# Attention value products with the values as the stationary operand, in four column groups

**Profile.** How to read it: one execution, slowest core, us unless ns; L and a number is a source line. 1 busy time by engine, 2 the same in 40 slices (tenths; PEclk the granted TensorE clock), 3 DMA queues, 4 the chain that set the end, 5 groups by cost and what they waited for, 6 DMA issues and landing times.

```text
span 2987.8 us, 54969 instructions
## 1 busy us (share of the span) xinstructions
PE 2715.6 (91%) x22016; PEld 1816.9 (61%) x22016; DVE 1903.4 (64%) x4021; ACT 1845.0 (62%) x2879; POOL 382.7 (13%) x424
## 2 busy tenths in 40 slices
PE   4899979998999999999999999999999998998888
PEld 2556646655665666566756665566657665663665
DVE  5687746677767565756576656665666666656664
ACT  3766756655666666656565666576667656665734
POOL 4666630000010001000100000000100010010000
PEclk8999989999999999999999999999999999999999
DMA  2010125433332212222222222222222122110002
GB/s 70 17 29 15 57 99 207 170 138 111 116 124 76 77 64 98 81 77 72 83 83 80 75 73 97 81 72 72 91 87 77 56 87 70 57 63 23 26 24 80
DMA packets 59612, 235.86 MB, mean 79 GB/s; under 512 B 6696, under 2 KB 25184, under 8 KB 40800
## 3 DMA queue, kind: packets, MB, share of 16 engines
q1 hardware_dynamic: 57824, 228.14, 21.9%
q0 software_dynamic: 1536, 4.20, 0.5%
HBM read 200.57 MB, written 31.72 MB: 78 GB/s over the span
## 4 chain that ended last, share of the span: by engine, by line
PE 52%; DVE 16%; ACT 11%; issue 4%; POOL 2%; DMA 0%; ACTq 0%; DVEq 0%; SPq 0%
PE up L2406 16%; PE c_down L2421 14%; PE up L2153 8%; ACT g L1668 3%; PE c_down L2478 2%; DVE c_lo L2058 2%; PE c_front L2162 2%; DVE c_mx L1922 1%; PE c_front L2175 1%; PE c_front L2288 1%; DVE c_room L1840 1%; PE c_front L2153 1%; PE c_front L2292 1%; POOL c_xlo L1476 1%; ACT L1668 1%
## 5 line engine op out<-in xcount | busy, mean ns | idle before, releaser
L2058 DVE TENSOR_TENSOR c_lo<-g,c_hi 128x512 bf16<-128x512 f32 x720 | 484.6, 690 | 313.7 <-ACT c_hi L1670 296.7
L1668 ACT ACTIVATE g<-up,b 128x512 f32<-128x512 f32 x508 | 347.9, 685 | 499.8 <-PE up L2406 484.3
L1670 ACT ACTIVATE c_hi<-g 128x512 bf16<-128x512 f32 x688 | 433.1, 630 | 25.1 <-PEq L139 3.5
L2406 PE MATMUL up<-xT,c_ring 128*128 128x512 bf16 x1536 | 370.4, 379 | 7.1 <-ACT g L1668 6.9
L2406 PE MATMUL up<-xT,ring 128*128 128x512 bf16 x1506 | 367.4, 382 | 6.7 <-DVE g L2037 6.0
L2421 PE MATMUL c_down<-ring,c_hi 128*128 128x256 bf16 x2048 | 351.9, 274 | 13.6 <-DVE c_lo L2058 6.7
L2421 PE MATMUL c_down<-c_ring,c_hi 128*128 128x256 bf16 x2048 | 349.6, 274 | 7.6 <-DVE c_lo L2058 7.5
L2421 PE MATMUL c_down<-ring,c_lo 128*128 128x256 bf16 x1024 | 280.9, 274 | 0.0
L2421 PE MATMUL c_down<-c_ring,c_lo 128*128 128x256 bf16 x1024 | 280.6, 274 | 0.0
L1476 POOL TENSOR_TENSOR c_xlo<-room,c_xhi 128x512 bf16<-128x512 f32 x48 | 55.8, 1176 | 1513.9 <-ACT c_xhi L1516 1513.9
L2421 PEld LDWEIGHTS c_down<-ring,c_hi 128*128 128x128 bf16 x2048 | 197.4, 98 | 79.2 <-issue 12.6
(11 more groups left out here) (394 smaller groups left out, 5691.3 us busy)
## 6 DMA issues: line engine op xcount, KB each, us to landing
ring<-kept_dense SPq DMA_DIRECT2D x56, 1024.0 KB, 4.8
c_ring<-kept_dense SPq DMA_DIRECT2D x56, 1024.0 KB, 4.8
c_ring<-kept_experts SPq DMA_DIRECT2D x57, 512.0 KB, 3.3
room<-in_WB SPq DMA_DIRECT2D x16, 1024.0 KB, 6.9
c_ring<-kept_experts SPq DMA_DIRECT2D x23, 384.0 KB, 3.4
kept_dense<-ring SPq DMA_DIRECT2D x8, 1024.0 KB, 4.8
kept_dense<-c_ring SPq DMA_DIRECT2D x8, 1024.0 KB, 4.8
c_ring<-in_WC SPq DMA_DIRECT2D x9, 512.0 KB, 4.5
```

Of the source, the lines that this page charges most:

```text
L1668: act.activation(g[:, h % 4, :], ub[n % 2][:, :], ACT.Gelu, bias=bias).then_inc(g_ready.sem, 1)
L1670: act.activation(hi14[:, a, :], g[:, h % 4, :], ACT.Copy).then_inc(hi_ready.sem, 1)
L2058: dve.tensor_tensor(lo14[:, a, :], g[:, h % 4, :], hi14[:, a, :], ALU.subtract).then_inc(lo_ready.sem, 1)
L2406: last = pe.matmul(ub[n % 2][:, :], r[:, wp, o + q * P:o + (q + 1) * P], xT[:, xp, q, :], start=(m == 0 and q == 0), stop=(m == 2 and q == ...
```

**Timings so far.**

- median of 3 runs: 2986.19 us (2985.88 to 2988.89)
- span of the profiled execution: 2987.8 us
- TensorE products busy: 2715.6 us (91%), 22016 of them
- weight loads busy: 1816.9 us (61%)
- VectorE busy: 1903.4 us (64%)
- ScalarE busy: 1845.0 us (62%)
- GpSimd busy: 382.7 us (13%)
- chain that ended last, by engine: PE 52%, DVE 16%, ACT 11%, issue 4%, POOL 2%
- mean granted TensorE clock: 0.984

**Task.**

```python
# layer 1, second half; x is 16 x 256 x 256 (batch, tokens, width), HEADS = 16, HD = 16
h = _rms(x, n1_w)
heads = lambda w_: (h @ w_.T).reshape(B, T, HEADS, HD).transpose(0, 2, 1, 3)
q = _rms(heads(wq), qn_w)
k = _rms(heads(wk), kn_w)
v = heads(wv)
scores = jnp.einsum('bhqd,bhkd->bhqk', q, k) * HD ** (-0.5)
causal = jnp.tril(jnp.ones((T, T), bool))
scores = jnp.where(causal[None, None], scores, -jnp.inf)
attn = jax.nn.softmax(scores, axis=-1)
ao = jnp.einsum('bhqk,bhkd->bhqd', attn, v).transpose(0, 2, 1, 3).reshape(B, T, C) @ wo.T
...
```

**Change tried.** The operands of the value product change places. Stationary is now a 128x32 tile of the values of one head: 16 value columns, the column of ones and 15 further columns, which are the next head's (zeros behind the last head), so `SPAN` is 32. Moving are the weights, 256 and 128 columns. The outputs of four heads stand in 32 partitions each of one bank, so a group fills one bank 128 x 256. ScalarE copies it to SBUF (`oT`, token `Vx`), and once per sequence TensorE transposes the four copies back in f32, two times four 128x128 blocks into the banks of the scores (token `B`), from where ScalarE copies to `ou` as before. VectorE waits for the whole former group before it writes the weights, and TensorE waits for `ou` at the third stack and not at the fourth.

```diff
@@ -878,9 +878,12 @@
         if q:
             tokens.append("V%d" % (n - 1))
         tokens += ["Wb%d" % n, "+3"]
+        if q:
+            tokens.append("Vx%d" % (n - 1))
     if b == 0:
         tokens[-1:-1] = ["K2"]
-    return " ".join(tokens + ["+2", "V%d" % (b * (HEADS // GROUP) + HEADS // GROUP - 1)])
+    last = b * (HEADS // GROUP) + HEADS // GROUP - 1
+    return " ".join(tokens + ["+2", "V%d" % last, "+1.3", "Vx%d" % last, "+1", "B%d" % b])
 
 
 def maxima_order(b):
@@ -1082,9 +1085,9 @@
 def phase_bc(nc, c, out):
 
 
-    KF, KE, KR = 109, 17, TILES * SUB + 5 + 13 + 9 + 2 * sum(kind != "B" for kind, _ in FIRST_LOADS)
+    KF, KE, KR = 109, 17, TILES * SUB + 5 + 14 + 9 + 2 * sum(kind != "B" for kind, _ in FIRST_LOADS)
     PB = GROUP
-    VW = HD + 1
+    VW, SPAN = HD + 1, 2 * HD
     with ExitStack() as x:
         def sb(name, shape, dt=F32):
             return x.enter_context(nc.sbuf_tensor("c_" + name, shape, dt))
@@ -1124,7 +1127,9 @@
         T = reuse(5 * TT, 1).rearrange("p (k n) -> p k n", k=5)
         z = reuse(TT, 1)
         pp, av, bv = (sb(n, [P, SEQS, SEQ + 1]) for n in ("pp", "av", "bv"))
+        at_out = at[1] - TT
         qkr, qsq = (z, reuse(TT, 1), vv[:, 0, :], vv[:, 1, :]), reuse(TT, 1)
+        oT = room[1][:, at_out:at_out + 2 * TT].rearrange("p (g n) -> p g n", g=HEADS // GROUP)
         vl_late = (tr.rearrange("p k n -> p (k n)").bitcast(BF16)[:, GROUP * 3 * P:GROUP * 3 * P + 2 * D]
                    .rearrange("p (q h d) -> p q h d", q=2, h=HEADS))
         T_ = T.rearrange("p k n -> p (k n)")
@@ -1139,7 +1144,8 @@
         qs, ks = sb("qs", [P, HEADS, 64], BF16), sb("ks", [P, HEADS, 64], BF16)
         qT = kk.rearrange("p k n -> p (k n)").bitcast(BF16).rearrange("p (h n) -> p h n", h=HEADS // 2)
         kz = [sb(f"kz{j}", [P, HEADS // 2, SEQ], BF16) for j in range(2)]
-        vh, vl = sb("vh", [P, SUB, HEADS, VW], BF16), (sb("vl", [P, 2, HEADS, HD], BF16), vl_late)
+        v_ones, vl = sb("vh", [P, SUB, HEADS * VW + SPAN - VW], BF16), (sb("vl", [P, 2, HEADS, HD], BF16), vl_late)
+        vh = v_ones[:, :, 0:HEADS * VW].rearrange("p s (h d) -> p s h d", h=HEADS)
         mx, mr = sb("mx", [P, 2, HEADS]), sb("mr", [P, 2, HEADS])
         nstack, negT = sb("nstack", [P, 2, P], BF16), sb("negT", [P, SEQ], BF16)
         npart = nstack[:, :, 0:3 * HEADS].rearrange("p q (h a) -> p q h a", h=HEADS)
@@ -1191,7 +1197,9 @@
         qkT_ps, qkT_ready = count("qkT_ps", 2 * SUB), count("qkT_ready", 2 * SUB)
         S_ps, mx_ready = count("S_ps", 12 * SEQS), count("mx_ready", 12 * SEQS)
         np_ready, negT_ps, negT_ready = count("np_ready", SEQS), count("negT_ps", SEQS, 4), count("negT_ready", SEQS, 4)
-        P_ps, p_f, p_hi, pv_ps = (count(n, HEADS * SEQS) for n in ("P_ps", "p_f", "p_hi", "pv_ps"))
+        P_ps, p_f, p_hi = (count(n, HEADS * SEQS) for n in ("P_ps", "p_f", "p_hi"))
+        pv_ps, oT_ready = (count(n, HEADS // GROUP * SEQS) for n in ("pv_ps", "oT_ready"))
+        back_ps = count("back_ps", SEQS)
 
         p_lo = count("p_lo", SEQS * HEADS)
 
@@ -1614,11 +1622,19 @@
                             act.activation(pf[:, n % PB, :], fb[n % 2][:, 0:3 * P], ACT.Exp).then_inc(p_f.sem, 1)
                     return f
 
+                def output_rows(q):
+                    def f():
+                        act.wait_ge(pv_ps.sem, pv_ps.at(t, q + 1))
+                        act.activation(oT[:, q % (HEADS // GROUP), :], fb[2 + q % 2][:, 0:SEQ],
+                                       ACT.Copy).then_inc(oT_ready.sem, 1)
+                    return f
+
                 def output(b):
                     def f():
                         for q in range(2):
-                            act.wait_ge(pv_ps.sem, pv_ps.at(t, (b + 1) * HEADS))
-                            act.activation(ou[:, q, :, :], fb[2 + q][:, 0:HEADS * VW].rearrange("p (h d) -> p h d", h=HEADS),
+                            act.wait_ge(back_ps.sem, back_ps.at(t, b + 1))
+                            act.activation(ou[:, q, :, :],
+                                           fb[q][:, :].rearrange("p (h d) -> p h d", h=HEADS)[:, :, 0:VW],
                                            ACT.Copy).then_inc(ou_ready.sem, 1)
                     return f
 
@@ -1637,6 +1653,7 @@
                         **{"Qx%d" % s: qkv(s) for s in range(SUB)}, **{"Tx%d" % s: stacks(s) for s in range(SUB)},
                         "X": roots,
                         **{"Nx%d" % b: negated(b) for b in range(SEQS)}, **{"O%d" % b: output(b) for b in range(SEQS)},
+                        **{"Vx%d" % q: output_rows(q) for q in range(SEQS * HEADS // GROUP)},
                         **{"E%d" % q: weights(q) for q in range(SEQS * HEADS // GROUP)}}
 
             def dense(i, plan, before):
@@ -1761,7 +1778,7 @@
 
             def memsets():
                 for m, value in ((pp[:, :, 0:1], -1e38), (av[:, :, 0:1], 0.0), (bv[:, :, 0:1], 0.0),
-                                 (vh[:, :, :, HD:VW], 1.0), (qs[:, :, 3 * HD:], 0.0), (ks[:, :, 3 * HD:], 0.0),
+                                 (vh[:, :, :, HD:VW], 1.0), (v_ones[:, :, HEADS * VW:], 0.0), (qs[:, :, 3 * HD:], 0.0), (ks[:, :, 3 * HD:], 0.0),
                                  (below[:, :, :], 0.0), (nstack[:, :, :], 0.0), (kz[0][64:P, :, :], 0.0),
                                  (kz[1][0:64, :, :], 0.0)):
                     R.done(dve.memset(m, value))
@@ -1943,7 +1960,7 @@
                         for n in range(q * GROUP + half * 2, q * GROUP + half * 2 + 2):
                             dve.wait_ge(p_f.sem, p_f.at(t, n + 1))
                             if n >= PB:
-                                dve.wait_ge(pv_ps.sem, pv_ps.at(t, n - PB + 1))
+                                dve.wait_ge(pv_ps.sem, pv_ps.at(t, n // GROUP))
                             dve.tensor_copy(ph[:, n % PB, :], pf[:, n % PB, :]).then_inc(p_hi.sem, 1)
                         for n in range(q * GROUP + half * 2, q * GROUP + half * 2 + 2):
                             dve.wait_ge(p_hi.sem, p_hi.at(t, n + 1))
@@ -2239,8 +2256,6 @@
                             if j == 0 and s < 2:
                                 pe.wait_ge(v_hi.sem, v_hi.at(t))
                             if j == 0 and s == 2:
-                                pe.wait_ge(p_f.sem, p_f.at(t, HEADS))
-                            if j == 0 and s == 3:
                                 pe.wait_ge(ou_ready.sem, ou_ready.at(t, 2))
                             bank = stack_banks(s)[j][:, :].bitcast(BF16)
                             for h in range(HEADS // 2):
@@ -2299,27 +2314,37 @@
                             score(n)
                     return f
 
-                def value(n):
-                    b, h = divmod(n, HEADS)
-                    if h == 0:
-                        pe.wait_ge(v_lo.sem, v_lo.at(t, 2 * (n // HEADS + 1)))
-                    pe.wait_ge(p_hi.sem, p_hi.at(t, n + 1))
-                    pe.wait_ge(*low_of(t, n))
-                    for q, blocks in ((0, ((0, 0),)), (1, ((P, 0), (SEQ, 1)))):
-                        o = fb[2 + q][:, h * VW:(h + 1) * VW]
-                        for a, (lo, kt) in enumerate(blocks):
-                            last = a == len(blocks) - 1
-                            hi_, lo_ = ph[:, n % PB, lo:lo + P], pl[:, n % PB, lo:lo + P]
-                            pe.matmul(o, hi_, vh[:, 2 * b + kt, h, :], start=(a == 0), stop=False, skip_group_check=True)
-                            pe.matmul(o[:, 0:HD], hi_, vl[b][:, kt, h, :], start=False, stop=False,
-                                      skip_group_check=True)
-                            i = pe.matmul(o, lo_, vh[:, 2 * b + kt, h, :], start=False, stop=last, skip_group_check=True)
-                    i.then_inc(pv_ps.sem, 1)
-
                 def values(q):
-                    def f():
-                        for n in range(q * GROUP, (q + 1) * GROUP):
-                            value(n)
+
+                    def f():
+                        b, first = divmod(q * GROUP, HEADS)
+                        if first == 0:
+                            pe.wait_ge(v_lo.sem, v_lo.at(t, 2 * (b + 1)))
+                        pe.wait_ge(p_hi.sem, p_hi.at(t, (q + 1) * GROUP))
+                        if q >= 2:
+                            pe.wait_ge(oT_ready.sem, oT_ready.at(t, q - 1))
+                        pe.wait_ge(*low_of(t, (q + 1) * GROUP - 1))
+                        bank = fb[2 + q % 2]
+                        for m, (vp, xp) in enumerate(((0, ph), (1, ph), (0, pl))):
+                            for kt, (lo, w) in enumerate(((0, SEQ), (SEQ, P))):
+                                for j in range(GROUP):
+                                    h = first + j
+                                    v = vl[b][:, kt, h, :] if vp else v_ones[:, 2 * b + kt, h * VW:h * VW + SPAN]
+                                    i = pe.matmul(bank[j * SPAN:j * SPAN + (HD if vp else SPAN), SEQ - w:SEQ], v,
```

(17 more changed lines are left out.)

**Forecast.** TensorE was taken to bound the affected stretches: about 13 us saved on products against 14 us of transposes, about nil, plus about 8 us of waits and copies coming through, gave 2995 us, range 2979 to 3042.

**Effect.** Change in run time: +0.25%.

The changed kernel takes 2993.24 us (median of 8 runs, 2990.07 to 2996.38) against 2985.35 us before (8 runs): a ratio of 1.0025, 95% interval 1.0016 to 1.0035. It is slower by about 8 us, 0.25%. The forecast was 2995 us.

A forecast was written before the change was run, and what follows sets the result against it.

The forecast's parts named there:

- The product group falls from 0.91 to 0.65 to 0.75 us and 64 groups save 13 us: Value products on TensorE: four column groups mostly run together, saving about 0.2 us in each of 64 groups, about 13 us.
- the lower bound: Value products on TensorE: a group takes no less than 0.6 us, since 24 products at the 25 ns pitch already take that.
- almost one for one: Stretches where the change acts: TensorE bounds them, so what it spends there is added to the time almost fully.
- Eight f32 transposes cost 0.87 us, 14 us in all, so TensorE's sum is about nil: Transposes back on TensorE: 0.87 us per eight, 14 us for 16 sequences, against about 13 us saved by the products.
- About 8 us for all waits and copies together: ScalarE's 26 us of copies, VectorE's longer wait and the sequence-end chain: about 8 us comes through to TensorE.
- 32 us of delay on VectorE: VectorE's overwriting of the weights: waiting for the whole group comes some 0.5 us later, 64 times, 32 us of delay.
- copy, transpose, copy: End of each sequence: a new chain of these three steps, counted within the about 8 us that comes through to TensorE.
- Nothing for the order: Dense work put behind the last products of each sequence: the prediction has no term for it.
- Column groups in a row, about 3070 us, one chance in six: Value products on TensorE: if column groups don't overlap, a group costs 1.07 us more, time about 3070 us; chance one in six.
- the forecast's faster side (2979 us): Value products: full overlap, 0.6 us a group, 20 us saved against 14 for transposes, delays hidden; about 2979 us.

**Why the prediction was right in the time and wrong in the sum behind it.**

The main cause of the measured 8 us is a new wait. TensorE stands idle for 21.8 us, in 15 of 16 sequences, ahead of the transposes back, because the ScalarE copy they read is queued behind the gelu and the split of a dense unit. With that copy moved directly behind the products the changed kernel took 2975.25 us, 21.5 us less than the 2996.7 us it would take on the same chip, and 14 us less than the kernel before (2989.24 us). But that gain isn't the new products': the kernel before with nothing but the change's order, 2.3 shares of dense work behind the last products of each sequence, took 2963.28 us. Against that the rest of the change costs 12 us even with the copy well placed.

The parts, as runs told them apart (each row is the difference of two kernels, one built on the other, so that the rows have to add up to the whole; in us, on the chip where the kernel before took 2989.24 us):

| part of the change | measured |
|---|---|
| dense work put behind the last products, order alone | -26 |
| new products and VectorE's wait for the whole group, together | -1 |
| 64 copies on ScalarE | +6 |
| transposes back, with the last copy directly behind the products | +7 |
| the transposes' wait for the queued copy | +21.5 |
| sum | +7.5 |

The whole change was not run on this chip; its ratio of 1.0025 is 7.5 us there. With the old products, the wait for the whole group alone cost 13 us (a ratio of 0.9960 against 0.9917).

- *The product group falls from 0.91 to 0.65 to 0.75 us and 64 groups save 13 us.* Right. It is 0.61 us from first start to next start, plus 0.10 us at its entrance, 0.71 us. The products of four column groups run together: eight of them take 0.17 us. The reason given for the lower bound, a pitch of 25 ns for each of the 24 products, is not what was found: four products start 2 to 5 ns apart. The saving is right on TensorE only. It was to reach the time almost one for one, and together with VectorE's longer wait 1 us of the 13 did. The Trainium skill ("TensorEngine Tiling (Array Packing)", section Key Properties) states that a change of the tiling mode drains TensorE. The trace agrees with that: 309 ns from a 512-column product to the group against 216 ns before, and 152 ns behind its last product; that a drain is their cause is not shown.
- *Eight f32 transposes cost 0.87 us, 14 us in all, so TensorE's sum is about nil.* Right: they take 0.87 us where they don't have to wait, 0.93 us behind the wait. Of the 14 us only about 7 reached the time.
- *About 8 us for all waits and copies together.* This is the step that failed. They cost about 40 us: 21.5 us for the transposes' wait, 6 us for the copies, and 12 us by which the cheaper products came short of their 13 us. For these 12 us VectorE's longer wait is the likely cause but not shown to be the whole of it: put alone into a kernel with the old products it grew by 15.4 us and cost 13 us, with the new products alone it grew by 6.6 us. The prediction named all three, and had 32 us of delay on VectorE. The end of the sequence was costed as a chain "copy, transpose, copy" and not by what stands ahead of the copy in ScalarE's order: between the product token and the copy token there is 1.3 of dense work, that is a gelu of 0.69 us and a split of 0.63 us that themselves wait for a product.
- *Nothing for the order.* The second failed step, of the opposite sign. The "+1.3" and "+1" were taken as room for the new tokens. In the kernel before they alone save 26 us (2963.28 against 2989.24 us). The same amount of dense work at the end of the order gives 2984.71 against 2985.99 us, nothing. TensorE's waits for the gates' gelu fell from 28.7 to 10.1 us, for the stacked queries from 23.0 to 13.5 us, and for the exponentials from 18.2 to 9.7 us. With the work at the end of the order the last of these fell too, to 4.9 us, and nothing was gained, so its fall alone is not what saves the time; the other two were 20.6 and 22.0 us there. Which of those two is the first cause stays open; the trace shows that with the change's order a dense gelu stands between the output copies and the stack copies, 1 us each, on ScalarE.
- *Column groups in a row, about 3070 us, one chance in six.* Didn't happen. That the groups overlap fully was the mechanism of the forecast's faster side (2979 us); they do overlap fully, and the time of 2993 us shows that the waits decided, not the products. The 3070 us left out the 8 us for waits and copies, and lay outside the stated range, whose top was 3042 us, in spite of its one chance in six.

That the time was forecast to within 2 us is luck: 26 us of gain left out and 7 us too much for the transposes stood against some 32 us of waits and copies set too low.

**What to carry to other kernels.**

Where engines follow one woven order, cost a new token by what stands ahead of it on its own engine, and put an evacuation that another engine waits for directly behind its producer: sixteen copies moved one place were worth 21.5 us. Before crediting or blaming an operation, try the change's order alone on the old kernel; here it was worth 26 us, three times the whole measured difference, and of the opposite sign. A coarser release of a buffer is not free where an engine already waits for it: releasing four heads at once and not one by one added 15.4 us to a wait of 173.1 us here and 13 us to the time. And a saving on the busiest engine is not yet a saving in time: of 13 us of products 1 us was left, with the wait that came along.

**What the runs showed of the hardware.**

Four bf16 products with a 128x32 stationary in four column groups run at the pace of one: in the trace they start 2 to 5 ns apart and a step of four with 256 and four with 128 moving columns takes 0.17 us. Entering this form from whole-array products costs about 0.09 us more than the next product would (309 ns from the start of a 512-column product against 216 ns), and the step behind the last small product is 0.15 us (152 ns, where the old group had 26 ns). Before, a product with a 128x128 stationary and 17 moving columns repeated every 25 ns, its weight load included, so 36 of them took 0.91 us, against 0.71 us for 24 of the new ones with their entrance. Eight f32 transposes of 128x128 repeat every 0.11 us (0.87 us in all).
